# Six raw buffers and four high halves instead of seven and three, in a two-layer graph kernel

### What does this kernel compute?

```python
h = item_feat @ W_item.T + b_item                 # 10000 x 128
b = x @ W_user.T + b_user
x = layernorm(x + relu(adj @ h + b))              # adj: 10000 x 10000
msg = x @ W + B
sens = exp(-(1.0 / adj - 1.0) ** 2 / (2.0 * 0.5 * 0.5))
weights = where(adj < 1.0, sens, 0.0)
x = layernorm(x + weights @ msg)
```

### What does the change do?

The number of raw buffers goes from seven to six and that of high halves from three to four. Both kinds have 2048 float32 columns a partition, so the memory used stays the same. All waits follow from the two constants.

```diff
-    RAW, HALVES, WBUFS, MSGS, ITEMS = 7, 3, WEIGHT_BUFFERS, 16, 3
+    RAW, HALVES, WBUFS, MSGS, ITEMS = 6, 4, WEIGHT_BUFFERS, 16, 3
```

### Where does the old version spend its time?

One profiled execution on the slowest core, in us unless ns is written; L12 is line 12 of the kernel. 1 busy time (PEld: TensorE's weight loads), 2 busy tenths in 40 slices (PEclk: granted clock), 3 DMA queues, 4 the chain that ended last, 5 costly groups with the idle time before them and its releaser, 6 DMA issues.

```text
span 1354.3 us, 14911 instructions; the slowest of 8 cores (1348.3 to 1354.3 us)
## 1 busy us (share of the span) xinstructions
PE 1322.9 (98%) x5940; PEld 1038.8 (77%) x5940; DVE 1133.9 (84%) x982; ACT 1073.7 (79%) x799; POOL 23.9 (2%) x50
## 2 busy tenths in 40 slices
PE   7999999999999999999999999999999999999897
PEld 5777777777777777777787777877777777778774
DVE  4768887888889889988899788988988889888975
ACT  4556777698878788888888888878877888897973
POOL 1100000000000000000000000000000000000000
PEclk9999999999999999999999999999999999999999
DMA  9999999999999999999999999999999899789950
GB/s 281 337 319 311 344 337 340 335 327 328 335 339 331 317 338 335 343 315 339 335 340 324 327 334 340 337 316 329 335 339 332 304 313 331 269 271 326 329 176 20
DMA packets 69093, 425.87 MB, mean 314 GB/s; under 512 B 7966, under 2 KB 9856, under 8 KB 29216
## 3 DMA queue, kind: packets, MB, share of 16 engines
q1 hardware_dynamic: 63648, 406.07, 89.2%
q0 software_dynamic: 4800, 18.66, 4.8%
q10 hardware_dynamic: 576, 0.20, 0.1%
HBM read 421.05 MB, written 3.84 MB: 314 GB/s over the span
## 4 chain that ended last, share of the span: by engine, by line
PE 85%; DVE 5%; DMA 5%; ACT 3%; issue 1%; SPq 0%; DVEq 0%; ACTq 0%
PE stream L958 20%; PE stream L967 20%; PE stream L962 20%; PE second_own L1004 9%; DMA raw<-adj 4%; DVE low L879 3%; PE first_own L967 3%; PE first_own L958 2%; PE first_own L962 2%; PE both_own L1004 2%; ACT high L703 1%; DMA y<-item_t 1%; PE stream L982 1%; PE second_own L932 1%; PE spare L1025 1%
## 5 line engine op out<-in xcount | busy, mean ns | idle before, releaser
L879 DVE TENSOR_TENSOR low<-raw,high 128x2048 fp32r<-128x2048 f32 (+5 forms) x429 | 884.0, 2074 | 172.0 <-ACT high L703 171.2
L703 ACT ACTIVATE high<-raw 128x2048 fp32r<-128x2048 f32 (+5 forms) x429 | 743.4, 1738 | 202.7 <-DMA raw<-adj 112.1
L958 PE MATMUL stream<-high,feat_high 128*128 128x512 f32 (+4 forms) x1422 | 385.5, 393 | 5.9 <-ACT y L651 3.1
L967 PE MATMUL stream<-low,feat_high 128*128 128x512 f32 (+4 forms) x1422 | 366.4, 380 | 8.2 <-DVE low L879 7.9
L962 PE MATMUL stream<-high,feat_low 128*128 128x512 f32 (+4 forms) x1422 | 366.3, 380 | 0.0
L967 PEld LDWEIGHTS stream<-low,feat_high 128*128 128x128 f32 (+2 forms) x1422 | 259.1, 188 | 62.0 <-DVE low L879 11.8
L962 PEld LDWEIGHTS stream<-high,feat_low 128*128 128x128 f32 (+2 forms) x1422 | 260.5, 189 | 51.7
L958 PEld LDWEIGHTS stream<-high,feat_high 128*128 128x128 f32 (+2 forms) x1422 | 254.0, 189 | 57.9 <-ACT high L703 9.0
L1004 PE MATMUL second_own<-weights,msg 128*128 128x512 f32 x260 | 122.3, 593 | 0.0
L874 DVE SCALAR_TENSOR_TENSOR weights<-raw 128x1250 f32<-128x1250 f32 x68 | 98.9, 1454 | 1.9 <-PE both_own L1004 1.9
L696 ACT ACTIVATE weights<-weights 128x1250 f32<-128x1250 f32 x71 | 87.6, 1233 | 0.4 <-DVE weights L874 0.4
(11 more groups left out here) (157 smaller groups left out, 613.3 us busy)
## 6 DMA issues: line engine op xcount, KB each, us to landing
raw<-adj SPq DMA_DIRECT2D x311, 1024.0 KB, 12.2
raw<-adj SPq DMA_DIRECT2D x78, 625.0 KB, 11.6
raw<-adj SPq DMA_DIRECT2D x25, 837.0 KB, 10.5
over<-adj POOLq DMA_DIRECT2D x6, 625.0 KB, 14.7
x_blk<-x_t POOLq DMA_DIRECT2D x7, 512.0 KB, 10.3
early_weights<-weights POOLq DMA_DIRECT2D x5, 625.0 KB, 10.7
raw<-early_weights SPq DMA_DIRECT2D x5, 625.0 KB, 3.9
y<-item_t POOLq DMA_DIRECT2D x10, 256.0 KB, 8.4
```

What stands on the lines that cost most here:

```text
L703: nc.scalar.activation(high[x % HALVES][0:rows, 0:cols], raw[x % RAW][0:rows, 0:cols], ACT.Copy).then_inc(high_ready, 1)
L879: nc.vector.tensor_tensor(low[x % RAW][0:rows, 0:cols], raw[x % RAW][0:rows, 0:cols], f32(high[x % HALVES][0:rows, 0:cols]), ALU.subtract) ...
L958: nc.tensor.matmul(acc, feat_high[0:TILE[t], t, :], move_high[0:TILE[t], i * wide_all + at:i * wide_all + at + wide], start=starts and i = ...
L967: last = nc.tensor.matmul(acc, feat_high[0:TILE[t], t, :], move_low[0:TILE[t], i * wide_all + at:i * wide_all + at + wide], start=False, s ...
```

### What were the times without the change?

| | before |
|---|---|
| time, median of 3 | 1355.99 us (1355.72 to 1359.47) |
| time of the profiled execution | 1356.53 us |
| its span, slowest core | 1354.3 us (cores 1348.3 to 1354.3) |
| PE busy | 1322.9 us, 98% |
| DVE busy | 1133.9 us, 84% |
| ACT busy | 1073.7 us, 79% |
| granted TensorE clock, by core | 0.994 to 0.997 |
| DMA | 425.87 MB, mean 314 GB/s |
| chain that ended last | PE 85%, DVE 5%, DMA 5%, ACT 3% |

### Did it help?

New time over old: 1.0067, so slower.

| | before | after |
|---|---|---|
| time, median | 1355.99 us (1354.57 to 1359.47, 5 runs) | 1365.21 us (1362.78 to 1367.15, 5 runs) |
| ratio | | 1.0067, 95% interval 1.0056 to 1.0078 |
| profiled execution, time | 1356.53 us | 1362.78 us |
| its span, slowest core | 1354.3 us | 1360.6 us |
| spans of the eight cores, mean | 1351.3 us | 1356.9 us |

The kernel is 9.2 us slower. The profiled execution of after is the fastest of its five runs, so the two traces differ by 6.3 us in the slowest core's span and by 5.6 us in the mean of the cores; what the traces show is to be read against these. Over all five runs of after, the mean of the eight cores' spans has the median 1357.5 us; over 38 runs of the kernel before it is 1351.3 us. So a core is some 6 us slower, and the other 3 of the 9.2 us come from the cores lying further apart, since the time is that of the slowest.

A forecast was written before the change was run, and what follows sets the result against it. TensorE was taken to bound the kernel, with DMA also close to full. About 0 in the steady middle, 2 to 8 us lost and 1 to 3 us regained elsewhere gave about 2 us slower: 1358 us, range 1350 to 1375 us.

The forecast's parts named there:

- TensorE sets the pace and the DMA engines are close behind: Between 400 and 700 us: TensorE busy 299.28 of 300 us and sets the end; DMA share 1.00 at 333 GB/s.
- the fourth high half removes ScalarE's waits for TensorE: ScalarE's splits: most of its 87.0 us of waiting should go, off the path apart from a share of 11.8 us.
- The strongest case for the other side: Late low halves come from ScalarE held up by three high halves; 6 us of TensorE idling go: 1350 us; faster 0.17.
- A load issued one unit later is given back as a shorter landing: Steady middle: loads go out about 3 us later, two or three in flight keep DMA busy, sum about 0.
- The price of the smaller stock: From 150 to 400 and 1000 to 1280 us: fewer landed units may cost 2 to 8 us where a DMA is late.
- given back by the fourth high half: In those same stretches: 1 to 3 us may come back where ScalarE and VectorE run late.
- the forecast's net of 2: Whole kernel: about 2 us slower, all terms together.

### Why was the prediction right in direction and too small in size?

**Main cause: the raw buffer that was given up.** With six raw and three high buffers, so with that buffer taken away alone, the kernel took 1365.9 us (ratio 1.0074, 1.0059 to 1.0089), as much as the change's 1365.21 us (1.0067). And it costs time through loads that land late: with only half of each full unit loaded (and used twice), six and four buffers took 1352.22 us and seven and three 1353.36 us (1355.39 us with whole loads), so the difference vanished when the loads were short.

**The step that TensorE sets the pace and the DMA engines are close behind: right, but it was read too safely.** The forecast took 299.28 busy us of 300, between 400 and 700 us, as a TensorE that nearly never waits. After the change the busy time in that stretch is 299.44 us, and yet TensorE starts 1301 matmuls there instead of 1307 (on the slowest cores; 1304.9 instead of 1310.6 as means of the eight). Busy time hides these short waits; the counts of instructions show them.

**The step that the fourth high half removes ScalarE's waits for TensorE, and that they lie off the path: right.** With seven raw and four high buffers, in memory taken from the low features of 23 of the 79 tiles, the kernel took 1354.87 us, ratio 0.9993 (0.9983 to 1.0002); with the same borrowed memory and three high buffers the ratio was 0.9997 (0.9987 to 1.0007). The strongest case for the other side was that three high buffers hold ScalarE up, that this makes low halves late, and that some 6 us would come back. The same run refutes it: at most about 2 us came back, and weight loads still waited 11.1 us for low halves.

**"A load issued one unit later is given back as a shorter landing, so the steady middle costs 0": this step failed.** Landing went from 10.2 to 9.2 us as a mean of the cores' medians: 1.0 us came back of about 3. TensorE lost 1.7 us between 404 and 1008 us (as means of the cores), and the DMA share fell there from 0.993 to 0.987. The estimate had two weak supports. It was drawn from the slowest core alone, whose 12.2 us for a full unit was the longest landing of the eight; other cores' medians over all loads were 9.2 to 10.5 us, so there was less queue to shorten. And it took the 625 KB reloads near the end, which land in 3.9 us, as a sign that two or three loads keep the DMA engines busy; but in the stretch where they land the DMA engines had a share of 0.36 and moved 118 GB/s:

```profile
1280.00:1354.00 74.00, 62.85 (x311) 45.35 (x311) 47.85 (x102) 43.97 (x52) 0.00 (x0) 0.94 0.36 118
```

That is a short queue on engines with time to spare. With five raw buffers, 2.52 loads in flight moved 321 GB/s instead of 332 between 400 and 1000 us, and the kernel took 1406.73 us (ratio 1.0382).

What took up the rest was the landed stock ahead of TensorE: with seven buffers 3.56 units had landed and weren't finished, with six 2.95 (and 3.04 loads were in flight instead of 3.43). TensorE's waits for low halves grew from 11.3 to 14.9 us. The part of the stock that stands before ScalarE fell too, from 0.85 to 0.17 units, but that part doesn't decide: it is 0.31 with seven and four buffers, which cost nothing, and 0.34 with six and three, which cost 10.5 us.

**The price of the smaller stock, set at 2 to 8 us for the stretches from 150 to 400 and from 1000 to 1280 us, less 1 to 3 us given back by the fourth high half: about right there, and missing elsewhere.** In these two stretches together TensorE lost some 2 us in the traces, near the forecast's net of 2 (the middles of its bounds give 3). What the sum lacked lies outside them, and the measured net is 9.2 us. One part is the steady middle. Another comes ahead of 150 us, where the forecast didn't look. There TensorE first takes units more slowly than they are loaded, and the buffers fill; with seven, 27.0 units had landed by 105 us, with six 25.8, with five 24.6 (means of the cores). Then TensorE takes them faster than the DMA engines bring them: 153.8, 147.5 and 136.5 matmuls between 102 and 136 us. A buffer that is missing when the DMA engines have time to spare is transfer time lost, and with a DMA share of 0.99 in the stretch that follows there is little room to make it good. In the two traces this place costs TensorE some 2 us of 5.6. That division is read from one execution of each kernel and wasn't tested by a run of its own. The last part is the spread of the cores: over the runs their mean span grew by some 6 us, and about 3 us more come from the slowest core lying further above the mean. What makes it do so was not tested.

**The time.** 1365.21 us lies inside the forecast range of 1350 to 1375 us, 7.2 us over the forecast 1358 us. The width of the range holds it, not the sum, which had none of the parts just named. More chance was given to no change (0.45) than to slower (0.38), which is the direction it took.

### What carries over to other kernels?

When a ring of load buffers feeds an engine that is nearly as slow as the DMA, its depth is spent on three things: loads in flight, work under way, and a stock that carries the engine over a stretch in which it is faster than the loads. Count them on every core before giving a buffer away, and count the stock ahead of the engine that sets the pace, not ahead of the first one in line: here 3.56, 2.95 and 2.47 landed units with seven, six and five buffers, and the second buffer cost 41 us where the first cost 9. Read how many loads are enough from a stretch in which the DMA engines are busy. A producer's long wait for a free output buffer (87.0 us here) is no reason for another such buffer unless its consumer waits too; look for a matching wait on the engine that sets the pace. A producer's longer wait for its input is no proof of a loss either: with a fourth high half alone ScalarE's grew from 52 to 145 us at no cost. And compare instructions started per stretch, not busy time, where the engine is pipelined.

### What did the runs show of the hardware?

- Median landing times of the same loads differed between the cores of one execution by up to 2.8 us with seven raw and three high buffers (9.2 to 12.0 us), and up to 3.4 us with seven and four (8.7 to 12.1 us). With five raw buffers, and 2.52 loads in flight instead of 3.43, all cores lay between 7.6 and 7.9 us.
- The page's GB/s reached 344 in its best slice before and 342 after. The Trainium skill (HBM Reference, section "Specifications (TRN2)") gives about 358 GB/s a core when both cores of a pair stream; the best slices here stay 4% below that, with all eight streaming.
- With six raw and four high buffers, a load of 512 KB landed in 4.5 us with 1.70 loads in flight, one of 1024 KB in 9.4 us with 3.04 (means of the cores). At the 331 GB/s of the steady stretch 1024 KB take 3.2 us, so by this estimate its own transfer is a third of the time to landing.
